# Attention and mixture of experts: plain float32 scores for two more batches, column-tiled routers, and routing weights turned by VectorE

**Trace summary.** How to read it: one execution, slowest core, us unless ns; L and a number is a source line. 1 busy time by engine, 2 the same in 40 slices (tenths; PEclk the granted TensorE clock), 3 DMA queues, 4 the chain that set the end, 5 groups by cost and what they waited for, 6 DMA issues and landing times.

```text
span 167.1 us, 3025 instructions
## 1 busy us (share of the span) xinstructions
PE 160.8 (96%) x834; PEld 129.9 (78%) x834; DVE 141.6 (85%) x394; ACT 132.6 (79%) x247; POOL 48.2 (29%) x59
## 2 busy tenths in 40 slices
PE   7699999999999999999999999999999999999992
PEld 5466778989999878888888787888888888888860
DVE  2888957977997999997799989899999898989842
ACT  3347977898799799988597789889888889888842
POOL 3347066839996030000690000291000000000000
PEclk9999999999999999999999999999999999999999
DMA  4991000000000970000680100085010086010001
GB/s 110 374 426 57 4 0 0 2 4 0 0 0 11 248 255 0 0 0 10 212 287 4 56 6 0 31 268 211 2 65 0 20 273 217 0 65 4 0 0 63
DMA packets 7184, 13.72 MB, mean 82 GB/s; under 512 B 1096, under 2 KB 2016, under 8 KB 6912
## 3 DMA queue, kind: packets, MB, share of 16 engines
q1 hardware_dynamic: 7024, 13.53, 24.2%
q10 hardware_dynamic: 144, 0.00, 0.0%
HBM read 12.42 MB, written 1.11 MB: 81 GB/s over the span
## 4 chain that ended last, share of the span: by engine, by line
PE 90%; DVE 3%; DMA 2%; POOL 2%; ACT 1%; issue 1%; SPq 0%; ACTq 0%
PE bank L970 22%; PE bank L972 22%; PE bank L971 22%; PE bank L1064 9%; PE bank L1038 4%; PE bank L1026 3%; DMA early_sb<-early 2%; PE bank L1091 2%; PE bank L1050 2%; PE bank L1102 1%; PE bank L1080 1%; PE bank L1205 1%; DVE nmax L670 1%; DVE n_sb L644 1%; PE bank L1003 1%
## 5 line engine op out<-in xcount | busy, mean ns | idle before, releaser
L577 ACT ACTIVATE p_sb<-bank,late_sb 128x512 f32<-128x512 f32 x72 | 49.3, 685 | 6.3 <-PE bank L972 5.3
L589 ACT ACTIVATE t_hi<-pt_sb 128x512 fp32r<-128x512 f32 x64 | 40.3, 630 | 6.8 <-DVE pt_sb L906 6.1
L914 DVE TENSOR_TENSOR t_lo<-pt_sb,t_hi 128x512 fp32r<-128x512 f32 x64 | 43.8, 684 | 1.5 <-ACT t_hi L589 1.3
L970 PE MATMUL bank<-t_hi,w_hi 128*128 128x512 f32 x72 | 29.4, 408 | 0.2
L970 PE MATMUL bank<-h_hi,w_hi 128*128 128x512 f32 x72 | 28.9, 402 | 0.0
L972 PE MATMUL bank<-h_hi,w_lo 128*128 128x512 f32 x72 | 28.5, 396 | 0.0
L971 PE MATMUL bank<-t_lo,w_hi 128*128 128x512 f32 x72 | 28.5, 396 | 0.0
L971 PE MATMUL bank<-h_lo,w_hi 128*128 128x512 f32 x72 | 28.5, 396 | 0.0
L972 PE MATMUL bank<-t_hi,w_lo 128*128 128x512 f32 x72 | 28.5, 395 | 0.0
L408 POOL TENSOR_TENSOR ex<-euler,le 128x32 f32<-128x32 f32 x2 | 12.8, 6418 | 39.6 <-DVE le L716 39.6
L906 DVE TENSOR_TENSOR pt_sb<-p_sb,wb_even 128x512 f32<-128x512 f32 x32 | 21.9, 684 | 1.7 <-ACT p_sb L577 1.7
(11 more groups left out here) (132 smaller groups left out, 243.6 us busy)
## 6 DMA issues: line engine op xcount, KB each, us to landing
wb_even<-wt_dram SPq DMA_DIRECT2D x16, 256.0 KB, 5.0
w_sb<-wt_dram SPq DMA_DIRECT2D x16, 256.0 KB, 5.1
w_sb<-w SPq DMA_DIRECT2D x2, 1152.0 KB, 8.2
x_sb<-x SPq DMA_DIRECT2D x3, 256.0 KB, 4.3
out<-x_sb SPq DMA_DIRECT2D x3, 256.0 KB, 2.0
early_sb<-early SPq DMA_DIRECT2D x2, 192.0 KB, 3.8
x_sb<-x SPq DMA_DIRECT2D x2, 128.0 KB, 2.3
out<-x_sb SPq DMA_DIRECT2D x2, 128.0 KB, 1.7
```

Source lines behind the costliest of these rows:

```text
L577: act.activation(act_sb[:, K % SL], hid_ps[K % AHEAD][:], ACT.Gelu, bias=b1[:, k // HC, k % HC:k % HC + 1]).then_inc(gelu_ready, 1)
L589: act.activation(t_hi[:, K % SL], src[:, K % SL], ACT.Copy).then_inc(t_hi_ready, 1)
L914: dve.tensor_tensor(t_lo[:, K % SL], src[:, K % SL], full(t_hi[:, K % SL]), ALU.subtract).then_inc(t_lo_ready, 1)
L970: pe.matmul(ps, lhs[0], rhs[0], start=start, stop=False)
```

**Old kernel.**

| | before |
|---|---|
| time, median of 3 runs | 170.21 us (170.01 to 170.56) |
| profiled execution, its own time | 168.91 us |
| profiled execution, span | 167.1 us |
| PE busy | 160.8 us (96%) |
| DVE busy | 141.6 us (85%) |
| ACT busy | 132.6 us (79%) |
| POOL busy | 48.2 us (29%) |
| granted TensorE clock | 1.0 |
| chain that ended last, by engine | PE 90%, DVE 3%, DMA 2%, POOL 2% |

**Task.**

```python
# sa, ca, ga, sb, cb, gb: six vectors per batch, from silu(c) @ wmod
h = layernorm(x) * (1 + ca) + sa
scores = (h @ Wq.T) @ (h @ Wk.T).T               # 512 x 512 per batch
x = x + ga * (softmax(scores / sqrt(128)) @ (h @ Wv.T))
h = layernorm(x) * (1 + cb) + sb                 # "h2" in the kernel
probs = softmax(h @ router_w + router_b)         # 8 experts
weights = probs where in the top 2, else 0
shared = gelu(h @ sw1 + sb1) @ sw2 + sb2         # hidden size 256
mixed = sum_e weights[e] * (gelu(h @ rw1[e] + rb1[e]) @ rw2[e] + rb2[e])
x = x + gb * (shared + mixed)
```

**Patch.**

- Batches 2 and 3 project and score as batches 0 and 1 do; the splits of g, ht and q go.
- The router's matmuls swap operands: router_w, padded from 8 to 32 columns, is stationary, and each token tile of h2 moves, into its own 32 partitions of the bank. VectorE transposes the result in blocks of 32 x 32.
- The routing weights are turned by one such VectorE transpose instead of four of TensorE, in three kinds: whole, rounded, remainder. All three are stored to DRAM; the broadcasts follow the first store, and the operand of the expert-bias matmul (wt_t) is loaded by three DMAs after them. That matmul moves from k = 3 to k = 12.
- The routing's small tables move from a PSUM bank to SBUF.
- The second norm of batches 2 and 3 and the remainders of their h2 move from VectorE to GpSimd.
- Batch 0's last seven routing steps move behind the last row maximum; batch 1 does ten steps at the passage to the experts, then two per K; routings 2 and 3 begin at K = 20 and 34. Batch 3's second norm and router come at K = 8 and 13 (before: 26 and 31), batch 2's router at 5 (before: 14).

```diff
     KW = 64 + E
-    WHOLE = 96
-    PLAIN = 2
-    H2_LATE = ((B - 2, 0), (B - 1, 26))
-    LOGITS_LATE = ((B - 2, 14), (B - 1, 31))
+    G = 32
+    WHOLE, HI, LO = range(3)
+    H2_LATE = ((B - 2, 0), (B - 1, 8))
+    LOGITS_LATE = ((B - 2, 5), (B - 1, 13))
     VALUES_AT = {(1, 0): 0, (3, 0): 1, (HB * 2, HT - 1): 2, (U - 2, 0): 3}
-    ROUTE_ATTENTION = (6, 6, 6)
-    ROUTE_PASSAGE = (2, 4)
+    ROUTE_ATTENTION = (6, 6, 7)
+    ROUTE_PASSAGE = 10
     WEIGHTS_LO = ((), (), (0,), (1,), (2,), (3, 4), (5, 6), ())
-    NORM2_LAST = 20
-    H2_LO_LATE = ((B - 2, 19), (B - 1, 35))
     AHEAD = 4
     ROUTE_STEPS = 18
-    ROUTE_AT = (0, 3, 2)
-    WT_AT = (12, 12, 11)
+    ROUTE_FROM = {2: 1, 20: 2, 34: 3}
+    BIAS_AT = 12
...
+        router_w = late_sb[:, o:o + G]; o += G
...
+        q_f = sb("q_f", [P, 2, S])
...
+        wst = sb("wst", [P, 3, T, G])
+        flat_wst = wst[:].rearrange("p k t g -> p (k t g)")
+        wst_t = sb("wst_t", [P, 3, P])
...
+        wt_dram = nc.dram_tensor("wt_dram", [B, 3, G, S], F32).ap()
...
+            def load_split(b):
+                sp.wait_ge(wt_t_zeroed, 1)
+                sp.wait_ge(wt_split_stored, 32 * (b + 1))
+                if b >= 2:
+                    sp.wait_ge(accumulated, (b - 1) * NK)
+                for q, kind in ((0, HI), (32, LO), (64, HI)):
+                    sp.dma_start(full(wt_t[q:q + E, b % 2]), wt_dram[b, kind, 0:E]).then_inc(wt_t_in[b % 2], 16)
+
             def spread_weights(b):
 
-                sp.wait_ge(wt_rows_ready, b + 1)
-                sp.dma_start(wt_dram[b], wt_rows[WHOLE:WHOLE + E, b % 2]).then_inc(wt_stored, 16)
+                sp.wait_ge(wst_turned, b + 1)
+                sp.dma_start(wt_dram[b, WHOLE].rearrange("g (t n) -> t g n", t=T), wst_t[:, WHOLE]).then_inc(wt_stored, 16)
+                for kind in (HI, LO):
+                    sp.dma_start(wt_dram[b, kind].rearrange("g (t n) -> t g n", t=T), wst_t[:, kind]).then_inc(wt_split_stored, 16)
                 sp.wait_ge(wt_stored, 16 * (b + 1))
                 if b == 1:
                     sp.wait_ge(w_lo_ready, NE)
@@ -335,7 +333,8 @@
                         sp.wait_ge(wb_in[e], 16 * b)
                     if b >= 2:
                         sp.wait_ge(weighed_ready, (b - 1) * (NK - HC) - (NE - 1 - e) * HC)
-                    sp.dma_start(wb[b % 2][:, e - 1], wt_dram[b, e - 1:e].to_broadcast([P, S])).then_inc(wb_in[e], 16)
+                    sp.dma_start(wb[b % 2][:, e - 1], wt_dram[b, WHOLE, e - 1:e].to_broadcast([P, S])).then_inc(wb_in[e], 16)
+                load_split(b)
...
-            rsqrt_var(1, 2, var_eps2_ready, rstd2_ready)
             weights_lo(NE - 1)
-            rsqrt_var(1, B - 1, var_eps2_ready, rstd2_ready)
-            for b in range(2, B):
-                router_exp(b)
+            norm2(2)
+            h2_split_lo(2)
+            norm2(B - 1)
+            router_exp(2)
+            h2_split_lo(B - 1)
+            router_exp(B - 1)
...
+            def q_evict(b):
                 if b >= 2:
                     act.wait_ge(scores_ready, T * (b - 1))
-                if b >= PLAIN + 2:
-                    act.wait_ge(q_lo_ready, split_count(b - 2))
                 for n, (ps, cs) in enumerate(q_pieces(b)):
                     act.wait_ge(q_ready, q_count(b, n))
-                    act.activation(q_f[:, b, cs] if b < PLAIN else q_hi[:, b % 2, cs], ps, ACT.Copy).then_inc(q_hi_ready, 1)
+                    act.activation(q_f[:, b % 2, cs], ps, ACT.Copy).then_inc(q_f_ready, 1)
...
-                dve.tensor_tensor(lg[:, b], q_ps[:, b * T * E:(b + 1) * T * E].rearrange("p (t e) -> p t e", t=T),
-                                  rb_sb[:, None, :].to_broadcast([P, T, E]), ALU.add).then_inc(logits_ready, 1)
+                dve.transpose(lgt[:].rearrange("p t g -> p (t g)"), q_ps[:, 0:T * G]).then_inc(logits_turned, 1)
+                dve.wait_ge(logits_turned, b + 1)
+                dve.tensor_tensor(lg[:, b], lgt[:, :, 0:E], rb_sb[:, None, :].to_broadcast([P, T, E]), ALU.add).then_inc(logits_ready, 1)
...
-                dve.tensor_copy(wst[:, :, 64:64 + E].bitcast(F32R), wt)
-                step(dve.tensor_copy, wst[:, :, WHOLE:WHOLE + E], wt)
+                step(dve.tensor_copy, wst[:, WHOLE, :, 0:E], wt)
                 assert count[0] == ROUTE_STEPS * (b + 1)
-                dve.tensor_tensor(wst[:, :, 32:32 + E].bitcast(F32R), wt, wst[:, :, 0:E], ALU.subtract).then_inc(wst_ready, 1)
+                dve.tensor_tensor(wst[:, LO, :, 0:E].bitcast(F32R), wt, wst[:, HI, :, 0:E], ALU.subtract).then_inc(wst_ready, 1)
                 yield
-
-            def weights_t(b):
-                dve.wait_ge(wt_rows_ready, b + 1)
-                if b >= 2:
-                    dve.wait_ge(accumulated, (b - 1) * NK)
-                dve.tensor_copy(wt_t[:, b % 2], a_ps[0:KW, :]).then_inc(wt_t_ready, 1)
+                dve.wait_ge(route_steps_done, count[0])
+                dve.wait_ge(wst_ready, b + 1)
+                if b:
+                    dve.wait_ge(wt_stored, 16 * b)
+                    dve.wait_ge(wt_split_stored, 32 * b)
+                dve.transpose(wst_t[:].rearrange("p k n -> p (k n)"), wst[:].rearrange("p k t g -> p (k t g)")).then_inc(wst_turned, 1)
...
                     if u == U - 1:
-                        route_on(ROUTE_ATTENTION[2])
+                        route_on(ROUTE_ATTENTION[1])
                     if u >= 2:
                         row_sums(u - 2)
...
-                    route_on(ROUTE_PASSAGE[0])
-                    for t in range(T):
-                        norm2(2, t)
-                    route_on(ROUTE_PASSAGE[1])
+                    route_on(ROUTE_PASSAGE)
                 if u:
-                    if not first and 0 < b < B - 1:
-                        q_split_lo(b + 1)
-                    if first and b < B - 1:
...
-                if u == U - 2:
-                    route_on(ROUTE_ATTENTION[1])
+                if u == U - 1:
+                    route_on(ROUTE_ATTENTION[2])
                 if u >= 2:
                     residual(u - 2)
                     stats2(u - 2)
...
-                if b + 1 < B:
-                    if b and k == ROUTE_AT[b]:
-                        route = router_steps(b + 1)
-                    if b == 0 or k >= ROUTE_AT[b]:
-                        next(route, None)
+                if ROUTE_FROM.get(K, 1) > 1:
+                    route = router_steps(ROUTE_FROM[K])
+                if K >= min(ROUTE_FROM):
+                    next(route, None)
...
                 for late, when in LOGITS_LATE:
-                    if K == when + 1:
+                    if K == when + 2:
                         router_logits(late)
-                if b + 1 < B:
-                    if b and k >= ROUTE_AT[b]:
-                        next(route, None)
-                    if k == WT_AT[b] + 3:
...
+                if K >= min(ROUTE_FROM):
+                    next(route, None)
...
-                if b < PLAIN:
-                    pe.wait_ge(g_split_steps, 1)
-                    for n, (ps, cs) in enumerate(q_pieces(b)):
-                        if b == 0 and n == 0:
-                            pe.wait_ge(ht0_half_ready, 1)
-                        else:
-                            pe.wait_ge(ht_ready, b + 1)
-                        if b:
-                            pe.wait_ge(q_hi_ready, 1)
-                        pe.matmul(ps, g_f[:], ht[:, b, cs], start=True, stop=True).then_inc(q_ready, 1)
-                else:
-                    pe.wait_ge(ht_hi_ready, split_count(b))
-                    pe.wait_ge(ht_lo_ready, split_count(b))
-                    pe.wait_ge(g_split_steps, 3)
-                    if b > PLAIN:
-                        pe.wait_ge(q_lo_ready, split_count(b - 1))
+                pe.wait_ge(g_split_steps, 1)
+                for n, (ps, cs) in enumerate(q_pieces(b)):
+                    if b == 0 and n == 0:
+                        pe.wait_ge(ht0_half_ready, 1)
                     else:
-                        pe.wait_ge(q_hi_ready, b + 1)
-                    product(q_ps[:], (g_hi[:], g_lo[:]), (ht_hi[:, b % 2], ht_lo[:, b % 2])).then_inc(q_ready, 1)
+                        pe.wait_ge(ht_ready, b + 1)
+                    if b == 1:
+                        pe.wait_ge(q_f_ready, 1)
+                    elif b:
+                        pe.wait_ge(q_f_ready, b + 1)
+                    pe.matmul(ps, g_f[:], ht[:, b % 3, cs], start=True, stop=True).then_inc(q_ready, 1)
...
-                if b < PLAIN:
-                    pe.matmul(s_ps[n % 2][:], q_f[:, b, cs], ht[:, b], start=True, stop=True).then_inc(scores_ready, 1)
-                else:
-                    product(s_ps[n % 2][:], (q_hi[:, b % 2, cs], q_lo[:, b % 2, cs]), (ht_hi[:, b % 2], ht_lo[:, b % 2])).then_inc(scores_ready, 1)
+                pe.matmul(s_ps[n % 2][:], q_f[:, b % 2, cs], ht[:, b % 3], start=True, stop=True).then_inc(scores_ready, 1)
...
```

(141 more changed lines are left out.)

10 lines of the change are left out of this document (removed).

**After the run.** The kernel now needs 3.8% more time.

The changed kernel takes 176.53 us (175.88 to 177.0) where the kernel before takes 170.11 us: a ratio of 1.0378, with a 95% interval of 1.0329 to 1.0426. It is 6.4 us slower. The profiled execution of after has a span of 174.6 us; that of before took 168.91 us, 1.2 us less than its median, so the two traces differ by 7.5 us, and about 1 us of a lag read off them may not be the change's.

What follows compares the result with a forecast made beforehand. TensorE was taken to bound the kernel end to end: 1.4 (plain float32) - 1.8 (weight transposes) - 1.2 (routers) + 0.4 (stall) = -1.2 us, from 170.2 to 169.0 us, range 167.3 to 171.0.

Steps and rivals of the forecast that it cites:

- Plain float32 for batches 2 and 3: Batches 2 and 3, eight score tiles and two projections: 0.86 us each instead of 0.72, 1.4 us more.
- The routers: Router matmuls on TensorE: from 0.79 us each to an assumed 0.5, 4 x 0.3 = 1.2 us gained.
- The transposes of the weights: Four TensorE transposes of the routing weights removed: 4 x 0.44 = 1.8 us saved.
- VectorE would not become the limit: VectorE loses split remainders, the last two norms and evictions of transposed weights, so it shouldn't become the new limit.
- GpSimd's norm of batch 2 would be done in time: Batch 2's second norm on GpSimd should be done some two microseconds ahead of its transposes.
- The stall at the passage to the experts: First remainder ends 1.1 us before its matmul; a TensorE stall of 0.4 us was charged.
- 1.7 us at the worst: In the strongest opposing case, the late first GELU stalls TensorE by 1.7 us.
- Batch 1's logits less their maximum, forecast 1.7 us later: Batch 0's routing ends behind the last row maximum, moving batch 1's logits and ScalarE's exponential by about 1.7 us.
- The strongest counter-case of the prediction: Routers' column tiles run serially and the late GELU stalls TensorE: 171.9 us; slower was given 0.17.
- column tiles one after the other: Routers' four column tiles don't overlap: +0.4 us instead of -1.2.
- a late GELU: The first GELU, behind ScalarE's delayed exponential, comes late and stalls TensorE by 1.7 us.

**Why the prediction was wrong.**

The prediction took TensorE for the limit throughout, added and took away TensorE time, and came to 169.0 us, 1.2 us faster. The kernel takes 176.53 us, 6.4 us slower.

**The terms of TensorE's time came out close.** Plain float32 for batches 2 and 3 was put at +1.4 us; made alone in the kernel before it costs 1.2 us (ratio 1.0073, 1.0039 to 1.0107). The routers were put at 0.5 us each; in the chain of waits they take 0.35 instead of 0.79, 4 x 0.44 = 1.8 us saved, more than the 1.2 forecast. The transposes of the weights, 1.8 us, are gone. By these figures TensorE's work fell by 1.2 - 1.8 - 1.8 = -2.4 us; the last two are slots in a trace and were not timed alone.

**The step that failed was that VectorE would not become the limit, because it loses work.** The prediction counted off the VectorE instructions that go, and put nothing for a change in how long the others take. But the change also moves the routing's small tables from a PSUM bank to SBUF, so that most steps read two inputs from SBUF, and such an instruction waits while GpSimd runs one of its own. In the trace of after a step of 128 x 32 elements, 0.19 us alone, takes 0.42 to 1.08 us beside GpSimd's weight remainders, h2's remainder and norms, and ends 0.04 to 0.06 us after the GpSimd instruction. From 42 to 60 us there are eleven such steps (0.46, 0.42, 0.70, 0.68, 0.65, 0.43, 1.08, 0.65, 0.65, 0.64 and 0.86 us). They take 7.2 us together instead of 11 x 0.19 = 2.1, 5.1 us more. Nine of them, with 4.0 of the 5.1 us, lie ahead of batch 1's logits. ScalarE waits 4.0 us for these logits ahead of the first GELU, and the first accumulation comes 4.8 us late.

**This is the main cause:** with the tables put back into PSUM, and two routers placed later so that TensorE doesn't write that bank meanwhile, the changed kernel takes 171.89 us (ratio 1.0116 to the kernel before, 1.0076 to 1.0157) instead of 176.53; it accounts for 4.5 of the 6.4 us. The first of the eleven steps, which reads two tiles in SBUF but no table, still takes 0.45 us there, while the others are back at 0.2. With the tables in SBUF and GpSimd's weight remainders left out, the steps beside the idle GpSimd take 0.19 us, so it is GpSimd and not SBUF that makes them long. The Trainium skill, SBUF — State Buffer, section "Who interferes with whom", says that a VectorE instruction with two SBUF inputs contends with a GpSimd instruction that reads SBUF, and one with at most one SBUF input, outside the two-port modes, does not. The trace agrees for GpSimd's remainders and norms: a reduction keeps its 0.17 us beside them, and so does a step with a table in PSUM, 0.2 us. It does not agree for GpSimd's power, shown further below.

**The second cause shows the same signs.** GpSimd also got batch 3's second norm and the remainders of h2 for batches 2 and 3, to run while the experts do. VectorE's remainder t_lo and its weighing read two inputs from SBUF; beside this work they take 1.4 to 1.8 us instead of 0.68, and TensorE waits for t_lo. With the tables in PSUM and this work back on VectorE, at its old later steps, the kernel takes 169.83 us, ratio 1.0009 (0.9978 to 1.004): another 1.8 us. TensorE's waits for t_lo fall from 2.2 to 0.5 us by it. That the engine and not the later time of this work brings the gain is argued from these waits; the two were not run apart. The prediction looked only at whether GpSimd's norm of batch 2 would be done in time, as it was: it ends at 60.15 us and its transposes begin at 60.89.

**The stall at the passage to the experts was seen, and mis-sized.** The prediction charged 0.4 us, from the new order of batch 0's routing alone, with 1.7 us at the worst. TensorE waits 0.67 and 1.67 us there. Batch 1's logits less their maximum, forecast 1.7 us later, come at 57.52 us instead of 51.05, and with the tables in PSUM at 54.23. The order is worth about that worst while the tables lie in SBUF: with batch 0's routing dealt out as before the kernel takes 174.85 us, 1.5 us less by the ratios, which are loose (1.0291, 1.0236 to 1.0345, against 1.0378, 1.0329 to 1.0426). With the tables in PSUM the old order was not tried. The prediction missed the steps' length; and as TensorE ran dry ahead of the first accumulation, its granted clock then stood at 0.50 (1.2 instead of 2.4 GHz) from 63 to 65 us, and the six matmuls up to the second accumulation took 2.7 us instead of 1.5.

**The strongest counter-case of the prediction, 171.9 us, was built from the wrong parts:** column tiles one after the other and a late GELU. The first didn't happen, and the second had another, larger reason.

**What stays open:** with both causes undone the kernel only equals the one before, though TensorE should have some 2.4 us less to do. In its trace the first accumulation begins 2.3 us later than in that of before. Of this 1.1 us are there already at the first transposes of probabilities (14.03 us against 12.95); from 8 to 12 us the granted clock of this execution stood at 0.50 and 0.67, that of before at 1.0. Later there is one wait of 0.8 us ahead of the last transposes of probabilities; how the rest divides was not tried. The tables alone cost 1.4 us in the kernel before (171.83 us, ratio 1.0083, 1.0032 to 1.0134) and 4.5 us in the changed one. The traces fit this: in the kernel before six steps are long, by 2.0 us together, in the changed one eleven, by 5.1 us.

**What to carry to other kernels.**

When a change moves an operand between PSUM and SBUF, look up what GpSimd does at that time and re-price every VectorE instruction that then has two inputs in SBUF; it can be held until the GpSimd instruction beside it ends. Instructions with one input in SBUF are not all safe: a `tensor_scalar` was held too. Work given to an idle GpSimd is not free while VectorE is busy with such instructions. A short chain of small steps that feeds another engine's in-order queue, here one exponential ahead of the first GELU, should be followed to the matmul that it holds up before it is called off the path.

**What the runs showed of the hardware.**

- A VectorE step with two inputs in SBUF waits for the end of GpSimd's norm or remainder (128 x 256 to 128 x 512 elements, 0.7 to 1.5 us), but not for its power of 128 x 32 elements, which takes 5.89 us: t_lo beside it took 0.74 us. The Trainium skill, SBUF — State Buffer, section "Terms", says that the shared port pair is held for the full instruction and that the loser fully blocks; the norm and the remainders agree, the power does not, and there the measurement decides. From the timeline of after:

```profile
77.56 5.89 POOL L408 TENSOR_TENSOR ex<-euler,le 128x32 f32<-128x32 f32 x1 [7.38 <-DVE le L675]
...
78.07 0.74 DVE L851 TENSOR_TENSOR t_lo<-pt_sb,t_hi 128x512 fp32r<-128x512 f32 x1
```

- A held two-input instruction ends 0.04 to 0.06 us after GpSimd's where it takes 0.19 us alone (128 x 32), and 0.54 to 0.56 us after it where it takes 0.68 (128 x 512). In both cases that is some 0.13 us less than its own length, so a part of it seems to be done ahead of the wait.
- VectorE's `tensor_scalar` on 128 x 4 elements (ve, from the variances in mv, its one tensor input, in SBUF) takes 0.77 us beside h2's remainder in after, and ends 0.03 us after it; alone it takes 0.17 us.
- GpSimd is held up too: in the experts of after its norm's two instructions take 1.35 and 1.47 us, in the attention 1.04 to 1.10. Both began while VectorE was in a two-input instruction.
- Four float32 matmuls of 128 columns into four column tiles of one bank take 0.35 us together in the chain of after, where four transposes of as many columns take 0.44 us in that of before.
